# Moving one group of matmuls (weighted values of chunk 0) earlier in the TensorE order of an attention loop

### What does this kernel compute?

```python
x = x + attention(layernorm(x), ctx, ctx, mask, Wq, Wk, Wv, Wo)   # x 8x112x512, ctx 8x375x512
x = x + ffn(layernorm(x), w_gate_up, w_proj)
# attention: 16 query heads of 32, 4 key/value heads, softmax(QK/sqrt(32) + alibi) V, then Wo
def ternary_quant(w_fp32, g=64):
    w = w_fp32.astype(bfloat16)
    w_g = w.reshape(-1, g)
    scale = clip(mean(abs(w_g), axis=-1, keepdims=True), 1e-8, None)
    q = clip(round(w_g / scale), -1, 1)
    return w + ((q * scale).reshape(w.shape) - w)
# ffn: h = silu(x @ Wg) * (x @ Wu), rms_norm(h), @ Wp, with both weights ternary_quant'ed
```

### What was edited?

In steps 1 to 5 the four matmul pairs of `weighted_values(b, 0)` are issued after the second burst of key scores (chunk 1) and before the wait for the last row maxima that guards the first `group_means`. The wait for the copied keys, which frees bank 4, is issued there too. In steps 0 and 6 the order stays. `weight_sums(b, 0)` stays behind the third burst.

```diff
                 pe.wait_ge(mx_read, row_pairs(nxt, 3, 0))
                 key_scores(b, 1, 1, B67)
 
+                if b and more:
+                    pe.wait_ge(k_copied, b + 3)
+                    weighted_values(b, 0)
                 pe.wait_ge(mx_read, row_pairs(nxt, 3, 1))
                 group_means(2 * b, B23)
...
-                weighted_values(b, 0)
+                if b == 0 or not more:
+                    weighted_values(b, 0)
                 weight_sums(b, 0)
```

### Where does the old version spend its time?

The page is one execution under the profiler, slowest core; times in us unless marked ns, Lnnn a source line. Parts: engine busy times, 40 slices in busy tenths (PEclk is TensorE's granted clock), DMA queues, the critical chain, the costliest instruction groups (busy, mean ns, idle before and its releaser), DMA issues.

```text
span 382.7 us, 5843 instructions
## 1 busy us (share of the span) xinstructions
PE 370.9 (97%) x2304; PEld 179.9 (47%) x2304; DVE 270.8 (71%) x458; ACT 163.8 (43%) x240; POOL 59.7 (16%) x55
## 2 busy tenths in 40 slices
PE   8799999999999999999999999999999999999796
PEld 3555546353535444454334455565444444444242
DVE  2624544689797989888977479789978888878310
ACT  1222234364545555462706635367544355334100
POOL 0310200140405050505111100000010000124200
PEclk9899999999999999999999999999999999999999
DMA  8994399420202020000000000000000000001101
GB/s 304 287 205 87 90 205 199 140 82 1 83 2 81 2 83 1 2 2 1 2 1 2 1 2 2 0 2 0 2 1 0 2 0 3 0 27 37 47 27 55
DMA packets 8582, 19.77 MB, mean 52 GB/s; under 512 B 1727, under 2 KB 4159, under 8 KB 8299
## 3 DMA queue, kind: packets, MB, share of 16 engines
q1 hardware_dynamic: 4604, 12.52, 10.2%
q0 software_dynamic: 3152, 6.29, 9.0%
q10 hardware_dynamic: 799, 0.60, 0.7%
HBM read 23.78 MB, written 1.84 MB: 67 GB/s over the span
## 4 chain that ended last, share of the span: by engine, by line
PE 84%; DVE 7%; ACT 3%; POOL 2%; issue 2%; DMA 1%; SPq 0%; POOLq 0%; DVEq 0%
PE pair L1018 24%; PE pair L1048 8%; PE pair L754 7%; PE pair L819 6%; PE pair L767 6%; PE pair L798 6%; PE pair L740 5%; PE pair L747 5%; PE pair L806 5%; PE pair L779 3%; PE pair L813 3%; PE pair L763 3%; DVE row_max L509 2%; ACT e_sb L372 2%; PE pair L775 2%
## 5 line engine op out<-in xcount | busy, mean ns | idle before, releaser
L1018 PE MATMUL pair<-x2t,w_sb 128*128 128x384 f16 (+1 forms) x512 | 99.6, 352 | 0.0
L509 DVE TENSOR_REDUCE row_max<-pair 112x2 f32<-112x750 f32 x64 | 57.7, 934 | 30.6 <-PE pair L767 30.6
L1018 PEld LDWEIGHTS pair<-x2t,w_sb 128*128 128x128 bf16 x512 | 50.0, 98 | 47.8 <-issue 2.0
L372 ACT ACTIVATE e_sb<-pair 125x896 f32<-125x896 f32 x48 | 42.3, 917 | 17.1 <-PE pair L779 16.7
L767 PE MATMUL pair<-k_sb,q_all 32*112 32x375 f32 x256 | 33.0, 473 | 0.0
L448 ACT ACTIVATE ffn_f<-pair 128x384 f32<-128x384 f32 (+1 forms) x32 | 17.2, 538 | 31.4 <-PE pair L1018 31.3
L754 PE MATMUL pair<-xo_t,wqo 128*128 128x448 f32 x64 | 27.4, 576 | 0.8 <-ACT xo_t L346 0.8
L288 POOL TENSOR_TENSOR w_hat<-w_hat,w_sb 128x1024 bf16<-128x1024 bf16 x6 | 12.7, 2121 | 89.6 <-DVE row_max L509 89.6
L531 DVE RECIPROCAL rec<-pair 128x448 f32<-128x448 f32 x8 | 23.6, 2949 | 3.6 <-PE pair L806 3.6
L377 ACT ACTIVATE w2abs<-w_sb 128x1024 bf16<-128x1024 bf16 x24 | 25.3, 1055 | 0.6 <-DVE w_hat L545 0.6
L819 PE MATMUL pair<-wqo,xo_t 128*128 128x512 f32 x56 | 25.5, 598 | 0.0
(11 more groups left out here) (99 smaller groups left out, 500.5 us busy)
## 6 DMA issues: line engine op xcount, KB each, us to landing
ctx_sb<-ctx_t SPq DMA_DIRECT2D x8, 750.0 KB, 4.2
w_sb<-w_gu POOLq DMA_DIRECT2D x4, 1024.0 KB, 11.4
w_sb<-w_proj POOLq DMA_DIRECT2D x1, 2048.0 KB, 23.7
x_sb<-x SPq DMA_DIRECT2D x7, 256.0 KB, 5.8
out<-wqo SPq DMA_DIRECT2D x7, 256.0 KB, 2.0
wqo<-wq SPq DMA_DIRECT2D x1, 1024.0 KB, 7.9
wqo<-wo SPq DMA_DIRECT2D x1, 1024.0 KB, 5.6
q_bias<-max_sb SPq DMA_DIRECT2D x32, 1.8 KB
```

Of the source, the lines that this page charges most:

```text
L372: act.activation(e_v[:, c, 2 * p:2 * p + 2, :], pair[at][0:KC, :, 0:RS], ACT.Exp).then_inc(exp_done, 1)
L509: dve.tensor_reduce(row_max[:, 2 * p:2 * p + 2, r], pair[at][0:S, :, 0:NKEY], AX_X, ALU.max) \
L1018: last = pe.matmul(bank[to][:, 0:cols], w_gu_v[:, j, c, col:col + P], x2t[:, part, c, at:at + cols], start=(c == 0 and part == 0), stop=(c ...
```

### How long did it take before?

| what | value |
|---|---|
| median of three runs | 383.95 us (383.9 to 384.0) |
| profiled execution, its own time | 384.75 us |
| span of that execution in the trace | 382.7 us |
| busy: TensorE matmul / VectorE / ScalarE | 370.9 / 270.8 / 163.8 us |
| chain that ended last: TensorE / VectorE / ScalarE | 84% / 7% / 3% |
| one step (3 and 4), from one transpose of maxima to the next | 131.36 to 151.05, 151.05 to 170.73 us |
| step 4, second copy of group means on ScalarE | starts 165.62, takes 1.02 us |
| step 4, VectorE idle before its first and its second quantization | 1.47 us and 0.23 us |

### What was expected?

TensorE, nearly always busy, and a closed loop through TensorE, ScalarE and VectorE were taken to set the pace. Five steps of 0.62 us add 3.1 us, giving 387.0 us, 8 times in 10 between 385.8 and 387.9.

### Did it help?

The edit cost 0.95% of the run time.

| | before | changed |
|---|---|---|
| median | 383.98 us (383.85 to 384.34, 6 runs) | 387.73 us (387.39 to 388.04, 6 runs) |
| ratio to before | | 1.0095, 95% interval 1.0082 to 1.0108 |
| end of step 0 to end of step 6 in the trace | 72.32 to 194.77 = 122.45 us | 71.31 to 197.41 = 126.10 us |
| step 1 | 19.68 us | 19.85 us |
| steps 2 to 5, each (mean of four) | 19.68 us | 20.42 us |

The change costs 3.75 us, 0.95%. A step is counted here from one transpose of maxima to the next. The stretch from 151.05 to 170.73 us, which the text up to here calls step 4, is step 5; the one ahead of it is step 4.

The account below looks back on a forecast made before the run.

Parts of the forecast that it names:

- The loop is closed, so late means make a late step: Steps 1 to 5: TensorE's group means, ScalarE's copy, VectorE's quantization and row maxima gate TensorE's next row scores; delays carry over.
- The first means come 0.62 us later: After the second score burst: values start at 161.80, first means at 162.55 against 161.93, delaying second means, copy and quantization similarly.
- What is saved behind the third burst turns into waiting: Behind the second means: the 0.77 us of weighted values removed there becomes TensorE waiting for VectorE's row maxima.
- Five steps of equal size: Steps 1 to 5 each lose 0.62 us, 3.1 us in sum.
- The way to the other side, 0.15 us won a step on TensorE: VectorE's chain has slack, TensorE's order sets time: three starts cost 2.49 instead of 2.64 us; 383.2 us; chance of faster 0.08.

### Why was the prediction right, and which term was too small?

The main cause of the loss is that the moved weighted values stand ahead of the second group means, and a loop runs from those means through ScalarE's copy, VectorE's quantization and VectorE's row maxima to the next step's row scores. The second means start 0.76 us later behind the second score burst (4.82 against 4.06 us), and the repeating step grows by 0.74 us (19.68 to 20.42). With the values placed behind the second means the kernel took 385.35 us and the loss fell to 0.14 us a step. With VectorE taking the row maxima ahead of one multiplication in both kernels, the change cost 0.01 us a step (19.99 against 19.98).

The forecast was 387.0 us, in a range of 385.8 to 387.9; 387.73 us was measured. Step by step:

- **The loop is closed, so late means make a late step: right.** VectorE's row maxima end 0.05 us before TensorE's second half of row scores starts, before and after, and both come 0.73 us later relative to the second score burst (10.90 against 10.17 us). The weight loads of that half sat idle for 0.45 us until the row maxima with the change, and not before it. The Trainium skill says in "PSUM — Partial Sum Buffer", section "Engine vs sequencer instructions", that VectorE's queue is strict FIFO. This case's traces agree: the row maxima stood behind a multiplication of 0.69 us that they don't need, and came out ahead of it only where the program's order was changed.
- **The first means come 0.62 us later: too small.** The term was 0.87 us from the burst to the values plus 0.75 from the values to the means, less the 1.00 us that was there. The first part measured 0.87. The second measured 0.89 (163.71 to 164.60): I had taken it from the weight sums, which a transpose follows after 0.75 us; the full-width means start 0.14 us later than that behind such a group. 0.87 + 0.89 - 1.00 = 0.76 us; five times that is 3.8 us, against 3.75 measured. The wait for the last row maxima had held the first means before (they started 0.06 us behind the end of those maxima); with the change those maxima end 0.82 us ahead of them (162.84 + 0.94 = 163.78, against 164.60). So that wait is gone, and what it had cost is part of the 1.00 us.
- **What is saved behind the third burst turns into waiting: right, but at two places.** 0.56 us of it is waiting for the row maxima. The other 0.16 us is waiting for ScalarE's exponentials: they start 0.96 us behind the third burst, and with the moved values gone from there the row scores come 1.75 us behind it instead of 2.51. The forecast had only the maxima. Since the maxima set the end of the wait, the sum is the same.
- **Five steps of equal size: right in the sum only.** Step 1 loses 0.17 us, since its first row scores still follow step 0's old order; steps 2 to 5 lose 0.73 us each, and step 6 pays 0.55 us for step 5.
- **The way to the other side, 0.15 us won a step on TensorE: it didn't come.** From the second burst to the row scores of the batch after next TensorE needs 7.34 us, against 7.33 before. With the values behind the second means, where the second means are not delayed, its own order even costs 0.14 us.

One thing stays open: whether any order of VectorE's work gives the whole loss back with the change in place. Two were tried with it. The row maxima ahead of the last multiplication won 0.43 us a step, and that multiplication moved into the next step won 0.26; each made a new wait, of 0.29 and of 0.46 us.

### What carries over to other kernels?

A ready piece of work moved forward on the busiest engine is not free when something behind it starts a round trip through other engines: look for the instruction whose result comes back (here the second group means), and keep ahead of it only what it needs. Read waits of a pipelined engine from the distance between starts, with and without the wait (0.95 us behind two halves of row scores without one, 1.20 and 1.76 with one), and from the idle time of its weight loads (0.45 us here), because matmuls that are 97% busy can hide them. And run a reordering of the other engine on the kernel before as well as after: the same edit took 0.43 us off a step of the one and put 0.29 us on the other.

### What was not expected of the hardware?

- A small VectorE instruction of 0.18 us (it negates the row maxima, 112x16) took 1.05 us in every one of steps 2 to 5 of the kernel with the multiplication moved into the next step. It was listed from 163.19 to 164.24 us while GpSimd's multiplication ran from 163.07 to 164.22; in the changed kernel, where GpSimd's multiplication was over (161.79 + 1.14 = 162.93) before it began (163.82), it took 0.18. The Trainium skill says in "SBUF — State Buffer", section "SBUF: two separate sides", that GpSimd and a VectorE instruction in a mode with two ports, or with two inputs in SBUF while GpSimd reads SBUF, share one pair of ports as an exclusive lock, and that whichever starts second blocks until the first is done. The rows agree, with the end 0.02 us behind GpSimd's; that this instruction ran in such a mode is not shown otherwise. Not every VectorE instruction was held: two row maxima ran from 161.44 us beside another GpSimd instruction (160.99 to 163.11) and took 1.71 us, against 1.78 in the changed kernel (from 171.96 us) with GpSimd idle.
- The granted clock at the start differed between executions with the same work: its mean from 15.5 to 24.5 us was 0.81 in the profiled execution of the kernel before, so part of that stretch ran at the lower of the two levels (1.2 and 2.4 GHz), and 1.00 in that of the changed kernel. TensorE had been busy 7.71 and 7.60 us of the 9.5 us ahead of it. The first query matmuls took 7.95 us in the one and 6.25 in the other. That is why the two spans differ by 2.6 us where the steps differ by 3.65.
